# Moving the fourth weight sum of a block-recursive FFN kernel from GpSimd to VectorE, with earlier weight loads and two reorderings

**Profile.** The page is one execution under the profiler, slowest core; times in us unless marked ns, Lnnn a source line. Parts: engine busy times, 40 slices in busy tenths (PEclk is TensorE's granted clock), DMA queues, the critical chain, the costliest instruction groups (busy, mean ns, idle before and its releaser), DMA issues.

```text
span 1133.1 us, 24368 instructions; the slowest of 8 cores (1127.7 to 1133.1 us)
## 1 busy us (share of the span) xinstructions
PE 1108.2 (98%) x7900; PEld 769.2 (68%) x7900; DVE 798.7 (70%) x1150; ACT 389.3 (34%) x764; POOL 615.6 (54%) x569
## 2 busy tenths in 40 slices
PE   7979999999999999999999999999999999999997
PEld 4444446886478854888458884688647885488843
DVE  5556888888778676776768766786677867677654
ACT  4323334332343323533324333333235332343311
POOL 0000025697357854578364874568635785457835
PEclk9989999999999999999999999999999999999999
DMA  9899967787678757788578785787767775888713
GB/s 276 289 250 245 302 191 242 243 259 243 166 262 261 244 203 232 261 257 261 171 231 288 255 284 123 280 252 256 256 182 250 259 253 193 233 267 261 232 70 131
DMA packets 89677, 266.67 MB, mean 235 GB/s; under 512 B 36560, under 2 KB 36560, under 8 KB 84432
## 3 DMA queue, kind: packets, MB, share of 16 engines
q1 hardware_dynamic: 84144, 239.92, 66.5%
q0 software_dynamic: 2096, 13.89, 5.2%
q10 hardware_dynamic: 3312, 11.29, 2.7%
HBM read 232.83 MB, written 29.36 MB: 231 GB/s over the span
## 4 chain that ended last, share of the span: by engine, by line
PE 84%; DMA 6%; DVE 4%; ACT 2%; issue 1%; DVEq 1%; SPq 0%; ACTq 0%; POOLq 0%
PE pb L519 45%; PE pb L618 19%; PE pb L444 7%; PE pb L579 7%; DMA xbuf<-xe 3%; PE pb L499 2%; DMA winT<-win_t 2%; PE pb L430 2%; DVE stats L963 2%; PE pb L569 1%; DMA wbuf<-wgb_t 1%; ACT xnb L731 1%; ACT L716 1%; DVE c L1188 0%; DVEq L972 0%
## 5 line engine op out<-in xcount | busy, mean ns | idle before, releaser
L519 PE MATMUL pb<-tsum,wbuf 128*128 128x256 f16 x2688 | 320.9, 273 | 0.0
L519 PEld LDWEIGHTS pb<-tsum,wbuf 128*128 128x128 f16 x2688 | 261.9, 98 | 31.8
L519 PE MATMUL pb<-xnbT,wbuf 128*128 128x256 f16 x2016 | 248.0, 273 | 0.7 <-DVE u L1307 0.7
L519 PEld LDWEIGHTS pb<-xnbT,wbuf 128*128 128x128 f16 x2016 | 196.3, 98 | 24.9 <-issue 1.5
L1665 POOL TENSOR_TENSOR c<-c,s_sb 128x512 bf16<-128x512 bf16 (+1 forms) x63 | 79.1, 1256 | 166.5 <-ACT c L898 125.1
L1610 POOL TENSOR_TENSOR wbuf<-wbuf 128x1024 f16<-128x1024 f16 x77 | 163.6, 2125 | 1.1 <-DMA wbuf<-wgb_t 0.9
L1618 POOL TENSOR_TENSOR hbT<-c,silu 128x256 f16<-128x256 f32 x84 | 63.8, 759 | 158.4 <-ACT silu L825 157.9
L825 ACT ACTIVATE silu<-c 128x256 bf16<-128x256 f32 x252 | 103.8, 412 | 116.4 <-DVE c L1307 112.9
L1307 DVE SCALAR_TENSOR_TENSOR c<-pb,pu 128x512 f32<-128x512 f32 x168 | 111.5, 685 | 8.1 <-PE pb L519 6.8
L618 PE MATMUL pb<-wbuf,hbT 128*128 128x512 f16 x504 | 112.0, 379 | 1.5 <-ACT pu L860 1.1
L1307 DVE SCALAR_TENSOR_TENSOR pu<-pb,pu 128x512 f32<-128x512 f32 x84 | 58.0, 690 | 64.0 <-PE pb L519 52.8
(11 more groups left out here) (154 smaller groups left out, 1438.6 us busy)
## 6 DMA issues: line engine op xcount, KB each, us to landing
wbuf<-sums SPq DMA_DIRECT2D x84, 768.0 KB, 4.6
wbuf<-wgb_t SPq DMA_DIRECT2D x84, 512.0 KB, 4.6
wbuf<-wd_t SPq DMA_DIRECT2D x21, 1536.0 KB, 10.2
hbT<-winq SPq DMA_DIRECT2D x28, 768.0 KB, 5.6
wbuf<-wga_t SPq DMA_DIRECT2D x84, 256.0 KB, 4.3
out<-xbuf SPq DMA_DIRECT2D x31, 512.0 KB, 9.9
xbuf<-xe SPq DMA_DIRECT2D x6, 2048.0 KB, 12.2
wdfull<-wgu_t SPq DMA_DIRECT2D x11, 1024.0 KB, 14.3
```

What stands on the lines that cost most here:

```text
L519: ins = eng.matmul(bank[:, half * 256:half * 256 + 256], w[:, half * 512 + kc * 128:half * 512 + kc * 128 + 128], rhs(kc), start=(first an ...
```

**Starting point.**

- time, median of 3: 1133.69 us (1133.67 to 1136.3)
- time of the profiled execution: 1134.87 us
- its span on the slowest core: 1133.1 us (cores 1127.7 to 1133.1)
- mean granted TensorE clock, by core: 0.993 to 0.996 of full speed
- TensorE busy: 1108.2 us (98%)
- VectorE busy: 798.7 us (70%)
- GpSimd busy: 615.6 us (54%)
- of it the fourth sums, 77 of 2.13 us (2117/2126/2132 ns): 163.6 us
- ScalarE busy: 389.3 us (34%)
- loads of the second weight piece (A12, A22), median from issue to landing: 4.6 us

**Computes.**

```python
def _L0_attn_ref(x, lambda_log, gamma, W_in, b_in, W_out, b_out):
    u = jnp.einsum('bld,ed->ble', x, W_in) + b_in
    lam = jnp.exp(lambda_log)
    gu = gamma * u
    def step(h, gu_t):
        h = lam * h + gu_t
        return (h, h)
    ...
    out = jnp.einsum('bld,ed->ble', y, W_out) + b_out + x
    return out

def _L0_ffn_ref(x, w_gate, w_up, w_down):
    ...
    gate = jnp.einsum('bsd,hd->bsh', x, wg)
    up = jnp.einsum('bsd,hd->bsh', x, wu)
    h = jax.nn.silu(gate) * up
    return jnp.einsum('bsh,dh->bsd', h, wd)

xn = _layernorm(x, axis=-1)
s = _L0_attn_ref(xn, ...)
g = _silu(_L0_ffn_ref(xn, ...))
x = x + s * g
```

**Change tried.** The fourth sum of groups 1 to 11 goes from GpSimd, where it stood in `hidden` behind the first product, to VectorE, where it stands in `group` behind the hidden block of that engine and ahead of its last two sums. In tile 1 GpSimd issues three loads one group earlier: the warm-up rows, the output bias and W_in. ScalarE copies the two banks of down product Q1 ahead of the layer norm rows 0 and 1 of the next tile, not behind them. VectorE adds the bias to tile 2's residual rows in the down projection's seventh product, not in and behind the last ones. The table WIN_SUMS is written out, with the same calls.

```diff
@@ scalar_prog
             for j in range(4):
+                if k >= 2 and j < 2:
+                    down_copy(k, j)
                 if k < NT:
                     ln_apply(k + 1, j)
                 if k == 1 and j >= 2:
                     store_in(j - 2)
-                if k >= 2 and j < 2:
-                    down_copy(k, j)
@@ vector_prog
-        def fourth_sum(k):
-            G = grp(k, 0)
+        def fourth_sum(G):
             eng.wait_ge(s_ws[G % 2], n_w(G))
             eng.wait_ge(s_wb[G % 2], n_w(G))
-            if k == 2:
+            if G in (NG, NG + 1):
                 eng.wait_ge(s_iss[1], 48)
-            eng.tensor_sub(slot(G, S4), slot(G, A12), slot(G, S2)).then_inc(s_s4v, 1)
+            eng.tensor_sub(slot(G, S4), slot(G, A12), slot(G, S2)).then_inc(s_s4v if G % NG == 0 else s_s4, 1)
@@ down
                 if m == 1:
                     eng.wait_ge(s_dsilu, n_b(k, 4))
+                if k == 1 and m == 0:
+                    for j in range(3):
+                        residual(2, j)
                 if k == 1:
                     eng.wait_ge(s_down, n_q(1, Q4, m))
                 add(cdn, 2 + m, u3[m])
@@
-                if k == 1:
-                    residual(2, m)
+                if k == 1 and m == 0:
+                    residual(2, 3)
@@
                 if k < NT and m == 0:
-                    fourth_sum(k + 1)
-                if k == 1 and m == 1:
-                    residual(2, 2)
-                    residual(2, 3)
+                    fourth_sum(grp(k + 1, 0))
@@ group (VectorE)
                                      silu[:, 0:256], ALU.mult, ALU.mult).then_inc(s_d, 1)
+            if g + 1 < NG:
+                fourth_sum(G + 1)
             eng.wait_ge(s_p, n_p(G, P3))
@@ gpsimd_prog
-        def fourth_sum(G):
-            eng.wait_ge(s_ws[G % 2], n_w(G))
-            eng.wait_ge(s_wb[G % 2], n_w(G))
-            if G == NG + 1:
-                eng.wait_ge(s_iss[1], 48)
-            eng.tensor_sub(slot(G, S4), slot(G, A12), slot(G, S2)).then_inc(s_s4, 1)
@@ hidden
                            silu[:, 768:1024]).then_inc(s_l, 1)
-            if g + 1 < NG:
-                fourth_sum(G + 1)
             eng.wait_ge(s_a, n_a(G, A_S12))
@@
             eng.wait_ge(s_sd, g + 1)
-            if g == 1:
+            if g == 0:
                 eng.dma_start(xw[:, 0:2 * D].rearrange("p (j c) -> p j c", c=D),
                               xe[0:WARM, :].rearrange("(j p) c -> p j c", p=128)).then_inc(s_xw, 16)
+            if g == 2:
+                eng.dma_start(boutb[:, :], bout_h[0:1, :].to_broadcast([128, D])).then_inc(s_bout, 16)
             if g == 3:
-                eng.dma_start(boutb[:, :], bout_h[0:1, :].to_broadcast([128, D])).then_inc(s_bout, 16)
-            if g == 4:
                 eng.dma_start(winT[:, :], win_t[:, :]).then_inc(s_win, 16)
```

More of the change, by code:

```diff
@@ L40 @@
 NBUSY = 16
-WIN_SUMS = {8: (0,), 9: (1, 2), 10: (3, 4), 11: (5,)}
 A11, S2, S1, S3, A12, A22, S4 = range(7)
@@ L1383, in vector_prog @@
                 weight_sums(g)
-                for i in WIN_SUMS.get(g, ()):
-                    win_sum_op(i)
+                if g == 8:
+                    win_sum_op(0)
+                if g == 9:
+                    win_sum_op(1)
+                    win_sum_op(2)
+                if g == 10:
+                    win_sum_op(3)
+                    win_sum_op(4)
+                if g == 11:
+                    win_sum_op(5)
                 if g == G_WIN:
```

**Forecast.** TensorE, busy 98% of the span, was taken to bound the kernel, so gains come only from its waits: 6.5 + 1.3 + 0.8 + 0.7 - 2 = 7.3 us, from 1133.7 to 1126.4 us, range 1123.5 to 1130.5 us.

**Outcome.** Change in run time: +1.1%.

| | before | after |
|---|---|---|
| time, median of 4 | 1134.01 us | 1147.63 us (1142.85 to 1149.62) |
| span of the slowest core, profiled execution | 1133.1 us | 1141.3 us |
| TensorE busy | 1108.2 us | 1113.7 us |
| VectorE busy | 798.7 us | 835.4 us |
| GpSimd busy | 615.6 us | 474.8 us |

The kernel became slower: the ratio to before is 1.0106, 95% interval 1.0085 to 1.0126. The medians in this document are of all executions of a kernel, the ratios leave out those in which one die ran at a clearly lower clock. The profiled execution of after, 1142.85 us, is the fastest of its four.

What follows compares the result with a forecast made beforehand.

Steps and rivals of the forecast that it cites:

- the fourth weight sum on VectorE: In 77 groups, 0.69 us each on VectorE, mostly fitting its idle time; 0.3 us TensorE wait on 7 tiles, 2 us lost.
- The rival named in the prediction: VectorE, full in scan groups, stalls; TensorE waits 0.15 us in 77 groups, 11.6 us lost, giving 1136 us; chance of slower 0.03.
- W_in's load: Ahead of tile 1's projection in: issued earlier, it lands in time even if slowed; TensorE's 6.5 us wait gained.
- The small reorderings: Tile 2's residual adds leave the stretch before the projection in, 1.3 us gained; Q1 copies first, 0.8 us in the sum.
- The small cast: VectorE's cast, held 2.08 us by GpSimd's fourth sum, is freed; the 0.7 us TensorE wait in tile 3 goes.

**Why the prediction was wrong.**

The forecast was 1126.4 us, within 1123.5 to 1130.5; measured were 1147.6 us.

**The main cause, the fourth weight sum on VectorE.** The prediction reckoned its 0.69 us against VectorE's idle time in a group, found that it fits without a scan and almost fits with one, and allowed 2 us in all. That step failed. What counts is not whether VectorE has room but what stands behind the sum in program order. It was put ahead of c12, VectorE's sum that finishes one block of a group's gate and up results. ScalarE's gate (the silu of that block) waits for c12, ScalarE's copy of the next group's first product stands behind that gate, VectorE's next sum waits for the copy, and from there the way leads through the sums u4 and c22 and the scan back to the fourth sum. Where a scan, or in tile 2 another sum of weights, fills the group, this ring without the fourth sum comes to 5.79 us against TensorE's 6.11, so 0.32 us were free; the sum puts in 0.70. The group grew to 6.49 us, 34 times, about 12.9 us. Shown by three kernels, each with its time and its ratio to before: with the fourth sum on VectorE as the only large part of the change 1148.2 us (1.0102); with the sum one place later, behind c12, and the same work on every engine, 1131.7 us (0.9959); with the sum left ahead of c12 and only ScalarE's copy moved ahead of the gate, 1130.5 us (0.9957). Without the fourth sum on VectorE and without the earlier loads it was 1133.9 us (0.9975), so the sum in its place cost some 14 us where 2 were allowed.

**The rival named in the prediction**, that VectorE stalls and TensorE waits 0.15 us in each of 77 groups, had the right sign and, with 11.6 us, nearly the right loss; its 1136 us came out too low mostly because it still counted the 6.5 us of W_in as gained. Its mechanism, a full VectorE, is refuted by the kernel with the sum one place later, and it was 34 groups that grew, by 0.38 us, not 77 by 0.15. That its loss came near is luck.

**W_in's load.** Forecast was that it lands in time and that all 6.5 us of TensorE's wait are gained. It did land in time, at 69.9 us on the slowest core, but the gain did not come. The load fills the DMAs while stores of weight sums are under way: from 40 to 65 us these moved 1.51 MB, before 2.44. One of them took 39.7 us (before 24.6 at most), VectorE waited 16.2 us for stores, and TensorE 6.5 us for VectorE. The warm-up rows, loaded one group earlier too, have a share in it that no run separates. With the earlier loads and the fourth sum back on GpSimd the time was 1135.3 us (ratio to before 0.9978), no better than without the loads (1133.9 us, 0.9975); with four stores left out besides, 1123.9 us (0.9896) and no such wait. The prediction weighed what the full DMAs would do to W_in and not what W_in would do to the others. The Trainium skill, "DMA: Bandwidth & Descriptors", section "Issuing engines are not separate DMA queues", says that DMAs from ScalarE, SyncE and GpSimd run on the same 16 engines and interleave; the trace agrees, a store issued by ScalarE took 39.7 us when GpSimd issued W_in's load 12 us after it.

**The small reorderings.** Forecast were 1.3 us for moving tile 2's residual adds and 0.8 us for taking the Q1 copies first. This held and was a little low: alone they brought the kernel to 0.9975 of before, and from tile 1's projection to the end 3.7 us. TensorE's waits for the copies (1.1 us) and for VectorE ahead of the projection (1.8 us) went to 0 and 0.4 us.

**The small cast.** Forecast was that the 2.08 us in which a cast of 128x8 elements stood beside GpSimd's fourth sum go away. They did: the cast took 0.17 us. The Trainium skill, "SBUF — State Buffer", section "SBUF: two separate sides", describes a port pair that certain VectorE operations and those of GpSimd take exclusively for a whole instruction, the other blocking; the trace agrees, the cast before ended within 0.02 us of the GpSimd operation. TensorE's listed wait for it had been 0.7 us, once, against some 14 us lost.

**What to carry to other kernels.**

Before moving an operation into the idle time of an engine, follow what stands behind it in program order, across the other engines, until the chain closes on the next turn of the loop, and compare that ring's length with the period: idle time is not slack. Putting the same operation behind the one that others wait for can be worth all of the difference, here 1148.2 against 1131.7 us. And where the DMAs are full, asking for a load earlier takes the time from another transfer; look for who waits on that one, on every core, as the slowest decides.

**What the runs showed of the hardware.**

- The waits that the trace lists for TensorE were far smaller than what was lost: 6.1 us in 34 waits, 0.17 us each in tile 6, while each of those groups was 0.38 us longer. The rest sits between matmuls, whose ends are modelled. The distance between two equal operations of successive groups gives the true figure.
- W_in's wait had cost more than its 6.5 us. Behind this wait the granted clock was 0.71 of full speed over 10 us: 0.50, the lower of its two levels (1.2 and 2.4 GHz), from 78 to 84 us, and 0.99 to 1.00 after that; the 64 matmuls of 256 columns lasted from 78.4 to 88.2 us; in the run without the wait the clock was 1.00 and they took 7.2 us. The stretch of each (busy times and counts of the engines, then clock, DMA share and GB/s), before and then the kernel with the earlier loads and four stores less:

```profile
78.30:88.30 10.00, 9.94 (x65) 7.44 (x66) 4.71 (x8) 3.94 (x7) 0.00 (x0) 0.71 1.02 321
```

```profile
71.50:81.70 10.20, 10.20 (x79) 6.99 (x76) 7.37 (x13) 4.55 (x8) 2.27 (x4) 1.00 1.01 360
```

- In tile 1 the transfers in flight shared the DMAs by packets, not by bytes. From 40 to 65 us of after the three busy queues moved 276, 264 and 275 packets, but 2.30, 1.91 and 1.51 MB; the load with packets of about 15 KB got the most, the stores with about 6 KB the least.
- VectorE and GpSimd hold each other up a little in either direction. In after, GpSimd's first product of a group took 941 ns in the mean (759 before), and the fourth sum on VectorE 799 ns, not the 690 of a sum of the same shape in tile 1. With the sum one place later, where it does not run beside that product, the product took 698 ns (last row):

```profile
L1619 POOL TENSOR_TENSOR hbT<-c,silu 128x256 f16<-128x256 f32 x84 | 79.0, 941 | 184.6 <-ACT silu L824 184.6
...
L1077 DVE TENSOR_TENSOR wbuf<-wbuf 128x1024 f16<-128x1024 f16 x84 | 67.2, 799 | 3.8 <-DMA wbuf<-wgb_t 3.8
```

```profile
L1619 POOL TENSOR_TENSOR hbT<-c,silu 128x256 f16<-128x256 f32 x84 | 58.6, 698 | 191.0 <-ACT silu L824 191.0
```

- What stays open: why the unprofiled executions of after lie up to 6.8 us above the profiled one. From tile 1's projection to the end all cores of the profiled one agree (1051.6 to 1054.0 us), so the spread between its cores comes from tile 1, where the stores land at very different times; in the others that was not looked at.
